# Turning and normalising attention outputs one query tile at a time, in PSUM bank 7

### What is the reference?

```python
def _L1_xattn_ref(q, k, v, Wq, bq, Wk, bk, Wv, bv, Wo, bo):
    B, S, D = q.shape                      # 4, 256, 128
    H, Hd = (NHEAD, HEAD_DIM)              # 16, 8
    qh = (q @ Wq.T + bq).reshape(B, S, H, Hd).transpose(0, 2, 1, 3)
    kh = (k @ Wk.T + bk).reshape(B, S, H, Hd).transpose(0, 2, 1, 3)
    vh = (v @ Wv.T + bv).reshape(B, S, H, Hd).transpose(0, 2, 1, 3)
    scores = jnp.einsum('bhqd,bhkd->bhqk', qh, kh) / jnp.sqrt(jnp.float32(Hd))
    attn = jax.nn.softmax(scores, axis=-1)
    out = jnp.einsum('bhqk,bhkd->bhqd', attn, vh)
    out = out.transpose(0, 2, 1, 3).reshape(B, S, D)
    return out @ Wo.T + bo
```

### What was edited?

Outputs are turned and normalised by query tile, each tile into bank 7; only the last tile of the last batch uses bank 6. In the loop the four transposes of a tile are issued in two pairs in consecutive steps (w % 16 of 6, 7, 12 and 13), and VectorE normalises the tiles behind the maxima of steps 38, 44, 54 and 60. The turn of the maxima no longer waits for a normalisation. After the loop, the two tiles of the third batch are normalised ahead of and behind the first half's addition and statistics, and ahead of its `ln_apply`.

```diff
--- before.py
+++ after.py
@@ -210,7 +210,7 @@
 
 
         adds = dict(q=8, qt=8, qe=8, s=B * H, mx=B * H, nmp=4 * B, nmt=4 * B, nmc=4 * B,
-                    st=B * H, p=B * H, pv=4 * B, oe=B, ot=B, on=B, fin_t=2, fin_e=2, fin=2)
+                    st=B * H, p=B * H, pv=4 * B, oe=B, ot=TB * B, on=TB * B, fin_t=2, fin_e=2, fin=2)
         at = {n: sem(f"at_{n}") for n in (*adds, "u", "ue", "em")}
         emask_in, nmstep = sem("emask_in"), sem("nmstep")
         at_nmd = [sem(f"at_nmd{g}") for g in range(4)]
@@ -769,8 +769,6 @@
                     pe.wait_ge(A["nmp"], pre["nmp"] + G + 1)
                     if G >= 1:
                         pe.wait_ge(A["nmc"], pre["nmc"] + G)
-                    if 4 * G >= H + LAG + 2:
-                        pe.wait_ge(A["on"], pre["on"] + (4 * G - H - LAG - 2) // H + 1)
                     for q in range(TB):
                         mm = pe.transpose(PS[0:2 * HGRP, 6, q * P:(q + 1) * P],
                                           nmpart[:, G, q, :, :].bitcast(f32).rearrange("p a n -> p (a n)"), ident)
@@ -810,21 +808,23 @@
                                            start=(k == 0), stop=(k == TB - 1), skip_group_check=True)
                     mm.then_inc(A["pv"], 1)
 
-                def turn_outputs(b):
-
-                    pe.wait_ge(A["oe"], pre["oe"] + b + 1)
-                    pe.wait_ge(A["nmc"], pre["nmc"] + min((H * b + H + 1 + LAG) // 4 + 1, 4 * B))
-                    if b >= 1:
-                        pe.wait_ge(A["on"], pre["on"] + b)
-                    for q in range(TB):
-                        for g in range(4):
-                            mm = pe.transpose(PS[:, 6 + q, g * P:(g + 1) * P],
-                                              oT[:, g * S + q * P:g * S + (q + 1) * P], ident)
-                    mm.then_inc(A["ot"], 1)
+                def turn_outputs(b, q, pair):
+
+                    bank = 6 if b == B - 1 and q == 1 else 7
+                    if q == 0 and pair == 0:
+                        pe.wait_ge(A["oe"], pre["oe"] + b + 1)
+                    if bank == 6:
+                        pe.wait_ge(A["nmc"], pre["nmc"] + 4 * B)
+                    elif pair == 0 and b + q > 0:
+                        pe.wait_ge(A["on"], pre["on"] + TB * b + q)
+                    for g in (2 * pair, 2 * pair + 1):
+                        mm = pe.transpose(PS[:, bank, g * P:(g + 1) * P], oT[:, g * S + q * P:g * S + (q + 1) * P], ident)
+                    if pair == 1:
+                        mm.then_inc(A["ot"], 1)
 
                 def turn_normalised(hf):
 
-                    pe.wait_ge(A["on"], pre["on"] + 2 * hf + 2)
+                    pe.wait_ge(A["on"], pre["on"] + 4 * hf + 4)
                     if hf == 0:
                         pe.wait_ge(A["mx"], pre["mx"] + NU)
                     for k in range(4):
@@ -856,14 +856,16 @@
                         shifted_scores(w)
                         if w >= 5 and w % 4 == 1:
                             weigh_values(*divmod((w - 5) // 4, 4))
-                        if w >= H + 7 and w % H == 7:
-                            turn_outputs(w // H - 1)
+                        if w >= H and w % H in (6, 7, 12, 13):
+                            turn_outputs(w // H - 1, w % H // 12, w % 6 % 2)
                     if p == NU + 2:
                         turn_normalised(0)
                     if p == NU + 6:
                         project_outputs(0)
                 weigh_values(B - 1, 3)
-                turn_outputs(B - 1)
+                for q in range(TB):
+                    for pair in range(2):
+                        turn_outputs(B - 1, q, pair)
                 keep_busy(5, 6)
                 turn_normalised(1)
                 keep_busy(5, 3)
@@ -998,7 +1000,7 @@
                 def take_outputs(b):
                     act.wait_ge(A["pv"], pre["pv"] + 4 * (b + 1))
                     if b >= 1:
-                        act.wait_ge(A["ot"], pre["ot"] + b)
+                        act.wait_ge(A["ot"], pre["ot"] + TB * b)
                     act.activation(oT[:, :], banks(4), ACT.Copy).then_inc(A["oe"], 1)
 
                 layer_norm(2 * L, (0,))
@@ -1335,27 +1337,19 @@
                     finish_queries(0, a, 2 + a)
                 ln_turned(2 * L, (1,))
 
-                def normalise(b):
-                    dve.wait_ge(A["ot"], pre["ot"] + b + 1)
-                    o = PS[:, 6:8, :].rearrange("p q (h c) -> p q h c", h=H)[:, :, :, 0:9]
+                def normalise(b, q):
+                    dve.wait_ge(A["ot"], pre["ot"] + TB * b + q + 1)
+                    o = PS[:, 6 if b == B - 1 and q == 1 else 7, :].rearrange("p (h c) -> p h c", h=H)[:, :, 0:9]
                     if L == 3:
                         dve.wait_ge(A["em"], b + 1)
-                        for q in range(TB):
-                            link(dve.tensor_tensor(ocor[:, q, :, :],
-                                                   umask[:, b, q, :].rearrange("p (h c) -> p h c", h=H),
-                                                   emask[:, b, q, :].unsqueeze(2).broadcast_to([P, H, 9]), ALU.mult))
-                        link(dve.tensor_tensor(ocomb[:, :, :, :], o, ocor[:, :, :, :], ALU.add))
-                        o = ocomb[:, :, :, :]
-                    link(dve.reciprocal(orec[:, :, :], o[:, :, :, 8]))
-                    for q in range(TB):
-                        ins = dve.tensor_tensor(onrm[:, TB * b + q, :].rearrange("p (h d) -> p h d", h=H),
-                                                o[:, q, :, 0:HD], orec[:, q, :].unsqueeze(2).broadcast_to([P, H, HD]),
-                                                ALU.mult)
-                        if q < TB - 1:
-                            link(ins)
-                    ins.then_inc(A["on"], 1)
-
-                done_norm = 0
+                        link(dve.tensor_tensor(ocor[:, q, :, :], umask[:, b, q, :].rearrange("p (h c) -> p h c", h=H),
+                                               emask[:, b, q, :].unsqueeze(2).broadcast_to([P, H, 9]), ALU.mult))
+                        link(dve.tensor_tensor(ocomb[:, q, :, :], o, ocor[:, q, :, :], ALU.add))
+                        o = ocomb[:, q, :, :]
+                    link(dve.reciprocal(orec[:, q, :], o[:, :, 8]))
+                    dve.tensor_tensor(onrm[:, TB * b + q, :].rearrange("p (h d) -> p h d", h=H), o[:, :, 0:HD],
+                                      orec[:, q, :].unsqueeze(2).broadcast_to([P, H, HD]), ALU.mult).then_inc(A["on"], 1)
+
                 for v in range(NU):
                     b, h = divmod(v, H)
                     dve.wait_ge(A["s"], pre["s"] + v + 1)
@@ -1379,17 +1373,18 @@
                     if v in (5, 6, 9, 10):
                         a = (5, 6, 9, 10).index(v)
                         finish_queries(1, a, 4 + a % 2)
-                    if v >= LAG + H + 8 and (v - LAG) % H == 8:
-                        normalise(done_norm)
-                        done_norm += 1
+                    if v >= LAG + H and (v - LAG) % H in (8, 14):
+                        normalise((v - LAG) // H - 1, (v - LAG) % H // 14)
 
                 if L != 2:
                     dve.wait_ge(biased, 2 if L == 1 else 4)
+                normalise(B - 2, 0)
                 add_half(0, 1, L, A["fin"], pre["fin"] + 1)
                 ln_statistics(2 * L + 1, 0)
+                normalise(B - 2, 1)
                 ln_apply(2 * L + 1, 0)
-                for b in range(done_norm, B):
-                    normalise(b)
+                for q in range(TB):
+                    normalise(B - 1, q)
                 add_half(1, 2, L, A["fin"], pre["fin"] + 2)
                 ln_statistics(2 * L + 1, 1)
                 ln_apply(2 * L + 1, 1)
```

### What does the profiler show before the change?

One profiled execution on the slowest core, in us unless ns is written; L12 is line 12 of the kernel. 1 busy time (PEld: TensorE's weight loads), 2 busy tenths in 40 slices (PEclk: granted clock), 3 DMA queues, 4 the chain that ended last, 5 costly groups with the idle time before them and its releaser, 6 DMA issues.

```text
span 779.2 us, 12849 instructions
## 1 busy us (share of the span) xinstructions
PE 678.7 (87%) x3929; PEld 481.9 (62%) x3929; DVE 556.2 (71%) x1507; ACT 395.0 (51%) x684; POOL 267.8 (34%) x463
## 2 busy tenths in 40 slices
PE   2785699989888889988988899999988889888997
PEld 2564467765666556755766655677756666655674
DVE  4475798877866279978766368888877877544886
ACT  1553454543565525534555616777744455531775
POOL 6725536642101033631100023666652100002563
PEclk9997789998999989999999999999999999998999
DMA  9111141100000200100000120111100000010011
GB/s 309 64 55 67 69 130 46 45 11 1 3 29 3 70 0 21 41 11 2 3 3 3 49 62 17 39 41 41 41 14 1 3 29 3 3 29 0 29 41 41
DMA packets 23948, 28.63 MB, mean 37 GB/s; under 512 B 3986, under 2 KB 19794, under 8 KB 23892
## 3 DMA queue, kind: packets, MB, share of 16 engines
q1 hardware_dynamic: 23892, 27.93, 11.4%
HBM read 22.28 MB, written 5.24 MB: 35 GB/s over the span
## 4 chain that ended last, share of the span: by engine, by line
PE 71%; DVE 17%; ACT 5%; issue 4%; POOL 1%; DMA 1%; DVEq 0%; SPq 0%; ACTq 0%; POOLq 0%
PE PS L625 10%; PE PS L626 9%; PE PS L627 9%; PE PS L808 6%; PE PS L762 6%; PE PS L791 5%; PE PS L491 4%; PE PS L647 4%; PE PS L788 4%; DVE consts L1370 2%; DVE negmax L1363 2%; PE PS L821 1%; DVE hid_lo L1285 1%; PE PS L542 1%; DVE qst L1331 1%
## 5 line engine op out<-in xcount | busy, mean ns | idle before, releaser
L1024 ACT ACTIVATE pT<-PS 128x512 f32<-128x512 f32 x192 | 109.9, 592 | 64.3 <-PE PS L791 58.6
L389 POOL TENSOR_TENSOR wpair<-ring,ones_col 128x128 fp32r<-128x128 f32 (+1 forms) x150 | 77.9, 519 | 142.1 <-PE PS L627 101.2
L1279 DVE TENSOR_TENSOR pT<-pT,PS 128x512 f32<-128x512 f32 x150 | 102.6, 685 | 29.2 <-ACT pT L948 22.9
L1285 DVE TENSOR_TENSOR hid_lo<-pT,hid_hi 128x512 fp32r<-128x512 f32 x150 | 112.1, 747 | 3.0 <-ACT hid_hi L955 1.6
L391 POOL TENSOR_TENSOR wpair<-ring,wpair 128x128 fp32r<-128x128 f32 (+1 forms) x150 | 101.5, 677 | 11.8
L791 PE MATMUL PS<-qst,kz 128*128 128x256 f32 x384 | 103.1, 355 | 2.0 <-ACT pT L1024 2.0
L955 ACT ACTIVATE hid_hi<-pT 128x512 fp32r<-128x512 f32 x150 | 93.6, 624 | 19.2 <-DVE pT L1279 18.2
L762 PE MATMUL PS<-kz,qst 128*128 128x256 f32 x384 | 85.9, 307 | 14.2 <-DVE negmax L1370 10.1
L625 PE MATMUL PS<-hid_hi,wpair 128*128 128x512 f32 x150 | 86.6, 577 | 5.8 <-DVE hid_lo L1285 5.8
L625 PE MATMUL PS<-xhi,wpair 128*128 128x512 f32 x204 | 85.1, 417 | 2.0 <-DVE pT L1279 1.8
L948 ACT ACTIVATE pT<-PS,ring 128x512 f32<-128x512 f32 x96 | 65.8, 688 | 37.0 <-PE PS L627 37.0
(11 more groups left out here) (231 smaller groups left out, 1239.2 us busy)
## 6 DMA issues: line engine op xcount, KB each, us to landing
ring<-in_mlp SPq DMA_DIRECT2D x48, 128.5 KB, 2.1
ring<-in_glu SPq DMA_DIRECT2D x27, 192.0 KB, 2.5
keys<-qst SPq DMA_DIRECT2D x18, 256.0 KB, 2.0
kz<-keys SPq DMA_DIRECT2D x36, 128.0 KB, 3.1
qst<-kfull SPq DMA_DIRECT2D x96, 4.0 KB
consts<-in_consts SPq DMA_DIRECT2D x1, 996.0 KB, 5.6
wq<-in_wq SPq DMA_DIRECT2D x3, 256.0 KB, 3.8
x_res<-in_x SPq DMA_DIRECT2D x1, 512.0 KB, 3.5
```

Source lines behind the costliest of these rows:

```text
L1024: act.activation(pT[:, w % 8, :], PS[:, 2 + w % 2, :], ACT.Exp, scale=sc).then_inc(A["p"], 1)
L1279: dve.tensor_tensor(hid[:, hf, :], src[:, hf, :], PS[:, 6 + hf, :], ALU.mult).then_inc(M["hid"], 1)
L1285: dve.tensor_tensor(hid_lo[:, kept, :], hid[:, kept % 2, :], hid_hi[:, kept, :].bitcast(f32), ALU.subtract).then_inc(M["lo"], 1)
```

### What were the times without the change?

| what | value |
| --- | --- |
| time, median of 3 runs | 783.16 us (781.19 to 783.5) |
| time of the profiled execution | 781.41 us |
| its span | 779.2 us |
| TensorE matmul (PE) busy | 678.7 us, 87% |
| VectorE (DVE) busy | 556.2 us, 71% |
| ScalarE (ACT) busy | 395.0 us, 51% |
| GpSimd (POOL) busy | 267.8 us, 34% |
| mean granted clock of TensorE | 0.96 |
| chain that ended last | PE 71%, DVE 17%, ACT 5%, issue 4% |

### What did the forecast say?

TensorE was taken to set the pace in the three attention loops, except where it waits to turn the row maxima. Sum: 783.2 - 13.7 + 2.0 - 0.7 = 770.8 us, range 767.5 to 775.5.

### What happened to the run time?

The kernel now needs 1.5% less time.

The changed kernel takes 770.87 us (median of 4 runs, 769.24 to 771.43) against 782.17 us before (median of 4 runs, 780.98 to 783.5): ratio 0.9849, 95% interval 0.9832 to 0.9866, 11.3 us less. The profiled execution took 769.24 us, with a span of 767.4 us (before 779.2 us).

What follows compares the result with a forecast made beforehand.

Steps and rivals of the forecast that it cites:

- The main cause: Turn of row maxima in the attention loops: its six waits for VectorE's normalisation, sharing bank 6, all go, 13.7 us.
- The delayed maxima: Attention loops: half normalisations delay the maxima, partly surfacing in layer 3 as more negmax wait; 2 us allowed.
- The unfavourable case: Separate halves push VectorE behind; TensorE loses over 1 us at some 15 maxima places, about 786 us; slower given 0.02.
- The reciprocals: VectorE's normalisation: each reciprocal is split in two, adding perhaps 0.1 us of VectorE time to each batch.
- The end of a layer: Wait at L831: normalising one tile while the other turns removes at most 1.0 us; 0.7 us counted.

### Why was the prediction right, and where its terms were off?

**The main cause.** In the kernel before, TensorE's list had the turn of the row maxima right behind the turn of a batch's outputs, both in PSUM bank 6, and it stood there 13.7 us in six waits until VectorE had finished the maxima of one more head and the whole normalisation. In the changed kernel these waits are gone, and the time fell by 11.3 us, from 782.17 to 770.87 us. With only this wait put back into the changed kernel it took 782.37 us, in two groups of times around 777 and 782.5 us, with 10.2 us in six waits in both traces, which are of the lower group. The prediction had this cause and gave 770.8 us. It left out a second cost of the same waits: behind the longest of them TensorE's clock fell, which cost about 2.5 us more in layer 3's loop, as told below.

**The sharing of the bank was not in itself the cost; the place was.** With the bank still shared and the outputs whole, but turned two steps later, the six waits were gone too and the kernel took 774.0 us. That is 8.2 of the 11.3 us. What the changed kernel has over that one, 3.1 us, goes with the wait for the maxima, which was 19.0 us there and 14.8 us in the changed kernel. The loops, between the copies of the outputs, took 110.4 us there and 107.1 us here, all at a granted clock of 1.00. Two things differ there and were not taken apart: the normalisation is halved, and each half stands where its transposes have been done for long, while in the other kernel VectorE stood 1.56 us in front of a whole one. With four transposes in one block in place of two pairs the kernel took 768.3 us, with the changed kernel's ratio inside its interval and the same 107.1 us in the loops, so the pairs do nothing. The Trainium skill (PSUM — Partial Sum Buffer, section "PSUM bank collisions raise a hardware error") asks that engines be kept apart by bank and group of 32 partitions, not by address, so a semaphore stays necessary as long as the two share bank 6. No run here tried it without one; in the run with a later turn the semaphore was there and TensorE did not wait for it.

**The delayed maxima.** The prediction said that VectorE's halves would no longer stop TensorE at once but would delay the maxima, above all in layer 3, and allowed 2 us. In the loops this is 1.6 us, all in layer 3, two waits of 0.8 us, both behind a second tile's half; over the whole kernel the wait for the maxima grew by 1.4 us, from 13.4 to 14.8. The term is right in kind and place, and 0.4 to 0.6 us too large. It does not add to a wait that was there: the kernel before has no wait for the maxima between the copies of its outputs. The unfavourable case, over 1 us lost at each of some 15 places and about 786 us, did not occur, as only these two of the twelve halves in the loops held TensorE up.

**The reciprocals.** Counted at 0.1 us more for each batch. Two of 0.25 us replace one of 0.35, so 0.15 us. VectorE's busy time rose from 556.2 to 557.6 us in all, of which 0.3 us lie between the copies of the outputs in the loops (78.14 to 78.46 us).

**The end of a layer.** The prediction took 0.7 us from the 1.0 us wait in front of the turn of the normalised outputs. That step failed in size: the wait went from 1.0 to 0.8 us, 0.2 us gained. The last batch's normalisation in the changed kernel's layer 3:

```profile
682.45 0.31 DVE L1345 TENSOR_TENSOR ocor<-consts,emask 128x144 f32<-128x144 f32 x1 [2.20 <-PE PS L821]
...
684.59 0.29 DVE L1350 TENSOR_TENSOR xn<-ocomb,orec 128x128 f32<-128x128 f32 x1
```

From 682.45 to the end of the last product it takes 2.43 us in eight instructions; the whole one took 2.18 us in six before. It starts 0.43 us earlier after the copy of the outputs (1.78 us against 2.21), since it need not await the second tile's transposes, and splitting gives 0.25 us of that back. In layers 1 and 2 nothing was to be had: the 1.0 us was a single wait, in layer 3.

**What the sum left out: the clock.** The granted clock is TensorE's clock as a share of its full speed, and a stretch mixes two levels, 1.2 and 2.4 GHz. The six intervals of the loops lost 13.98 us, more than 13.7 - 1.6 = 12.1. The rest is layer 3, where the granted clock was 0.93 in both intervals before and 1.00 after; TensorE's busy time there fell by 1.15 and 1.35 us. This belongs to the removed waits. In the kernel before, TensorE stood 3.2 us twice in layer 3's loop, and each time the clock fell to 0.50 between 0.3 us before the end of the wait and 0.6 us behind it, and was back at 1.00 within 4 us of that end. With the wait put back, which was then 2.3 us long, this happened behind the second of the two waits and not behind the first, in both traces. Behind the waits of 1.4 to 1.9 us in layers 1 and 2 it did not happen. In the changed kernel, and in the two other kernels without these waits, all six intervals ran at 1.00. What it takes for a wait to bring the clock down was not tried. In layers 1 and 2 the intervals became 6.9 us shorter, 0.5 us less than their waits of 7.4 us; that is most of the 0.6 us by which the loops fall short of 12.1 + 2.5 us. Elsewhere the clock on the whole went the other way. Stretches between two marks on ScalarE, length and granted clock:

| stretch | before | after | difference |
| --- | --- | --- | --- |
| last outputs of layer 1 to the exponential's table load of layer 2 (its experts) | 92.98 us, 0.94 | 95.36 us, 0.91 | +2.4 |
| head of layer 2's loop | 32.79 us, 1.00 | 34.05 us, 0.95 | +1.3 |
| last outputs of layer 2 to the table load of layer 3 | 149.18 us, 0.99 | 149.77 us, 0.98 | +0.6 |
| head of layer 3's loop | 36.66 us, 0.95 | 35.53 us, 1.00 | -1.1 |
| start to the table load of layer 1 | 189.00 us, 0.92 | 187.94 us, 0.92 | -1.1 |
| six intervals of the loops | 121.11 us | 107.13 us | -14.0 |
| all else | 157.48 us | 157.62 us | +0.1 |

Together -11.8 us, the difference of the spans. Of the first five stretches only the first and the third hold edited instructions, the ends of layers, and the one in the first moved by 0.03 us (3.97 us to 3.94 from the copy of the last outputs to the copy of the turned ones). The first four move with the clock, by +3.1 us together, against -2.5 us of TensorE's busy time inside layer 3's loop, so it nearly cancels; the start moved at the same clock, and one of its waits for VectorE, in code that the change does not touch, was 3.3 us instead of 4.9. The head of layer 2's loop took 32.8 us in all three traces with waits in front of the turned maxima and 34.1 to 34.4 us in the three without, so this loss goes with the new timing and is not scatter; why is open. With its terms at their measured size the sum is 782.2 - 13.7 + 1.4 - 0.2 = 769.7 us, 1.2 us under the median. The prediction fell within 0.1 us of it partly by luck: it forecast a fall of 12.4 us from 783.2, its allowance and its gain at the end were each about 0.5 us too large, and the clock was not in it. The Trainium skill (TensorE: Matmul & The Clock Gate, "Part 1: The HAM clock gate (the "warmup" mystery)") describes a gate that sets the clock by how busy TensorE has recently been. The traces agree in that every fall inside the six intervals came at the end of a wait of 2.3 or 3.2 us or right behind it; what sets the stretches elsewhere was not tried.

**What stays open.** The kernel with the wait put back had seven of ten times near 782.5 us and three near 777. The seven had mean granted clocks of 0.954 to 0.958 and the three of 0.963 to 0.966, which can account for the 5.4 us between them (an estimate from these clocks gives at most about 6 us), but no trace shows in which stretches the clock fell. Its median of 782.37 us does not differ from the kernel before (ratio 0.9986, 0.9964 to 1.0009), although its six waits are 3.5 us shorter. Of these, 1.6 us come back as waits for the maxima, and the 1.9 us that are left lie within that interval. So the wait itself is worth 8.1 to 8.3 us by the traces and 11.5 us by the medians.

### What carries over to other kernels?

When two uses of one PSUM bank alternate, look at which instruction comes next in each in-order list behind the first use, and what must be done on the other engine in between. Here moving the first use two steps away won 8.2 us without a new bank. Here, where the waiting engine set the pace and the other had slack, a wait that the profile books between two engines was worth nearly its full length (13.7 us waited, 11.3 us won). Subtract what the releasing engine's work will delay next, since that work has not gone, and look at TensorE's granted clock right behind each long wait: what it costs there goes with the wait. Put such work in its list where its input has long been ready, or it holds back what stands behind it.

### What did the runs show of the hardware that was not expected?

A long wait can cost TensorE more than its length. Behind two waits of 3.2 us the granted clock fell from 1.00 to 0.50, and TensorE's busy time in the two intervals was 1.15 and 1.35 us longer than without them; behind a wait of 2.3 us it fell in one of two places, the same one in two executions, and cost 1.6 us. The granted clock also changes stretches of code that is hardly edited or not at all by more than several terms of such a sum: 92.98 us at 0.94 against 95.36 us at 0.91, and 36.66 us at 0.95 against 35.53 us at 1.00. And halving a small operation on VectorE saves little of it: the reciprocal took 0.35 us for 32 elements per partition and 0.25 us for 16, the corrected sum 0.46 us for 288 and 0.31 us for 144.
